# A layer norm, attention-free mixing and FP6 kernel: statistics of tile 3 on VectorE, and new orders in the first three steps

### What does this kernel compute?

```python
xn = _layernorm(x)                       # no scale or shift
h = _layer_norm(xn, gamma, beta)
keys = h @ Wk.T + bk
values = h @ Wv.T + bv
key_att = keys @ Wka.T + bka
keys_weight = exp(key_att / sqrt(256))
keys_weight = keys_weight / cumsum(keys_weight, axis=1)
pooled_keys = cumsum(keys_weight * keys, axis=1)
xq, xs = _mx_quantize(xn)                # blocks of 32, grid FP6 e2m3
wq, ws = _mx_quantize(weight)
out = x + pooled_keys * values + (xq * xs) @ (wq * ws).T + bias
```

### What was edited?

ScalarE no longer takes the statistics of tile 3; VectorE does in step 0. Tile 0 is loaded ahead of Wk. ScalarE normalises tile 2 earlier in step 0 and makes the guess of the inverse root there, and writes the bias rows in step 1; in steps 1 and 2 the orders change, and step 2 opens with the exponentials. VectorE finds the block maxima and scales of tiles 2 and 3 one step earlier and refines the root in step 0. GpSimd makes value times pooled ahead of q in step 2. The wait values follow the new counts.

```diff
--- before.py
+++ after.py
@@ -309,8 +309,8 @@
                 sp.dma_start(dst[:], src.rearrange("(h p) k -> p h k", p=P)).then_inc(done, 16)
 
             rows_in(wka_nat, wka, s_wka)
+            load(0, 0, 0)
             rows_in(w_nat[KEY], wk, s_w[KEY])
-            load(0, 0, 0)
             for row, src in ((gamma_row, gamma), (beta_row, beta)):
                 sp.dma_start(row[:], src.rearrange("(a d) -> a d", a=1).broadcast_to((P, D))).then_inc(s_ln, 16)
             rows_in(w_nat[FFN], wf, s_w[FFN])
@@ -747,7 +747,6 @@
                     weight(0)
                     weight(1)
                     d_high()
-                    early_sums(3)
                     z_high_turned(0)
                     z_high_turned(1)
                     high(KEY, F[1])
@@ -755,29 +754,26 @@
                     high(VAL, G[3])
                     log_sum(1)
                     sum_beta(VAL, 4)
+                    normalise(0)
+                    normalise(1)
                     share(0)
+                    normalise(2)
+                    normalise(3)
                     take_keys(0)
-                    early_means(3, 5)
                     high(FFN, F[1])
                     share(1)
-                    normalise(0)
-                    normalise(1)
-                    normalise(2)
-                    normalise(3)
+                    z_high()
                     take_keys(1)
-                    z_high()
-                    early_squares(3, 6)
-                    early_variances(3, 7)
-                    bias_high()
+                    guess()
                 if k == 1:
                     weight(0)
+                    take_keys(0)
                     weight(1)
-                    take_keys(0)
-                    guess(1)
+                    bias_high()
                     log_sum(0)
                     take_keys(1)
+                    share(0)
                     d_high()
-                    share(0)
                     log_sum(1)
                     take_value()
                     normalise(0)
@@ -787,21 +783,21 @@
                     normalise(3)
                     z_high()
                 if k == 2:
-                    d_high()
                     weight(0)
                     weight(1)
+                    d_high()
                     log_sum(0)
                     take_keys(0)
+                    share(0)
                     guess(1)
-                    share(0)
                     take_keys(1)
                     log_sum(1)
                     share(1)
+                    take_value()
                     normalise(0)
                     normalise(1)
                     normalise(2)
                     normalise(3)
-                    take_value()
                     z_high()
                 if k > 2:
                     d_high()
@@ -945,7 +941,14 @@
                     d_low(0)
                     quantise()
                     dequantise()
-                if k > 1:
+                if k == 2:
+                    weigh_keys()
+                    z_low(1)
+                    d_low(0)
+                    attend()
+                    quantise()
+                    dequantise()
+                if k > 2:
                     weigh_keys()
                     z_low(1)
                     d_low(0)
@@ -1079,7 +1082,7 @@
                         return
                     q, r = (t, t) if t is not None else (n + AHEAD, (k + AHEAD) % GROUP)
                     if t is not None or k == 2:
-                        wait(dve, bn_done, J * (q + 1 if q < 2 else q - 1))
+                        wait(dve, bn_done, J * (q + 1 if q < 2 else q))
                     for j in range(J):
                         dve.bn_aggr(mean_var[:, r % GROUP, j, :], bn[:, r % GROUP, j, :]).then_inc(aggr_done, 1)
 
@@ -1094,10 +1097,10 @@
                         c = groups_before(n, k)
                         if which == 0:
                             if k <= 0:
-                                wait(dve, aggr_done, J * (min(k, -1) + 3))
-                                wait(dve, early_taken, k + 2)
+                                wait(dve, aggr_done, J * (k + 3))
+                                wait(dve, early_taken, min(k + 2, 1))
                             else:
-                                wait(dve, aggr_done, J * (n + AHEAD - 1))
+                                wait(dve, aggr_done, J * (n + AHEAD))
                             wait(dve, lnr_done, c)
                             dve.tensor_scalar(rad[:, 0, lo:hi], mean_var[:, lo:hi, :, 1], LN_EPS, None, ALU.add).then_inc(rad_step, 1)
                         else:
@@ -1138,7 +1141,7 @@
                 def sum_weights(h):
                     if runs(n, 0):
                         if h == 0 and k > 2 and runs(n, AHEAD):
-                            wait(dve, bn_done, J * (n + AHEAD - 1))
+                            wait(dve, bn_done, J * (n + AHEAD))
                         wait(dve, w_done, 2 * n + 1 + h)
                         wait(dve, share_done, 2 * (n - 2) + 1 + h)
                         dve.tensor_tensor_scan(sums[:, k % 2, h], w[:, k % 2, h], zeros, 0.0, ALU.add, ALU.add).then_inc(sum_done, 1)
@@ -1236,36 +1239,41 @@
                     low(KEY, F[1])
                     subtract_log(0)
                     low(VAL, G[3])
+                    block_max(1)
                     subtract_log(1)
-                    block_max(1)
                     block_scale(0, 1)
+                    tile_stats(3)
+                    block_scale(1, 1)
                     low(FFN, F[1])
-                    block_scale(1, 1)
+                    block_scale(2, 1)
+                    tile_mean_var(3)
                     value_coefs()
-                    block_scale(2, 1)
-                    take_early(3)
-                    tile_stats(4)
                     radicand(0)
                     radicand(1)
                     halve()
-                    tile_mean_var(4)
+                    block_max()
+                    block_scale(0)
+                    for s in range(5):
+                        refine(s)
+                    block_scale(1)
+                    tile_stats(4)
+                    block_scale(2)
                 if k == 1:
                     sum_weights(0)
+                    pool_keys(0)
                     sum_weights(1)
-                    pool_keys(0)
                     subtract_log(0)
-                    for s in range(5):
-                        refine(s, 1)
                     pool_keys(1)
                     subtract_log(1)
                     attend()
-                    block_max(1)
-                    block_scale(0, 1)
+                    tile_mean_var(4)
                     tile_stats(5)
-                    block_scale(1, 1)
+                    tile_stats(6)
                     tile_mean_var(5)
-                    block_scale(2, 1)
-                    tile_stats(6)
+                    block_max()
+                    block_scale(0)
+                    block_scale(1)
+                    block_scale(2)
                     tile_stats(7)
                     tile_mean_var(6)
                     tile_mean_var(7)
```

### Where does the old version spend its time?

How to read it: one execution, slowest core, us unless ns; L and a number is a source line. 1 busy time by engine, 2 the same in 40 slices (tenths; PEclk the granted TensorE clock), 3 DMA queues, 4 the chain that set the end, 5 groups by cost and what they waited for, 6 DMA issues and landing times.

```text
span 430.2 us, 7815 instructions
## 1 busy us (share of the span) xinstructions
PE 395.9 (92%) x2293; PEld 234.5 (54%) x2293; DVE 382.9 (89%) x785; ACT 334.8 (78%) x551; POOL 380.1 (88%) x215
## 2 busy tenths in 40 slices
PE   4449866799999999999999999999999999999996
PEld 3324433466656555555656665565555666666564
DVE  2995989699999999999999999999999998888675
ACT  1877946588888888889788888888889888888650
POOL 1696584999999999999999999999999999999952
PEclk9977898699999999999999999999999999999999
DMA  7904248367897787777778887777765566867642
GB/s 215 282 28 100 49 98 193 99 161 187 196 171 182 155 180 185 171 177 178 177 182 195 193 195 157 163 174 181 177 170 131 129 137 146 148 146 149 146 100 98
DMA packets 165396, 67.76 MB, mean 157 GB/s; under 512 B 131200, under 2 KB 165376, under 8 KB 165376
## 3 DMA queue, kind: packets, MB, share of 16 engines
q1 hardware_dynamic: 165376, 67.52, 67.8%
HBM read 18.22 MB, written 16.78 MB: 81 GB/s over the span
## 4 chain that ended last, share of the span: by engine, by line
PE 81%; issue 0%; POOL 0%; DVE 0%; DVEq 0%; POOLq 0%
PE product L455 15%; PE product L454 15%; PE product L456 15%; PE result_bank L495 7%; PE result_bank L472 6%; PE result_bank L474 6%; PE result_bank L473 6%; PE turned L455 3%; PE turned L456 3%; PE result_bank L466 3%; PE turned L454 3%; POOL attn L922 0%; DVE xs L1173 0%; DVEq L76 0%; POOL xd L895 0%
## 5 line engine op out<-in xcount | busy, mean ns | idle before, releaser
L454 PE MATMUL product<-z_turned,w_hi 128*128 128x512 f16 x320 | 123.1, 385 | 11.7 <-ACT keys L651 6.4
L455 PE MATMUL product<-z_turned,w_hi 128*128 128x512 f16 x320 | 123.3, 385 | 0.0
L456 PE MATMUL product<-z_turned,w_lo 128*128 128x512 f16 x320 | 123.0, 384 | 0.0
L1144 DVE TENSOR_TENSOR_SCAN sums<-w,zero_bank 128x512 f32<-128x512 f32 x64 | 77.2, 1208 | 1.6 <-ACT w L642 1.6
L1158 DVE TENSOR_TENSOR_SCAN pooled<-keys,zero_bank 128x512 f32<-128x512 f32 x64 | 76.8, 1201 | 0.1
L914 POOL TENSOR_TENSOR keys<-keys,w 128x1024 f32<-128x1024 f32 x32 | 75.8, 2370 | 0.0
L882 POOL TENSOR_TENSOR q<-z,q_mul 128x1024 fp8e4<-128x1024 f32 x32 | 61.5, 1922 | 14.3 <-DVE q_back L1197 14.3
L642 ACT ACTIVATE w<-product,att_bias,att_scale 128x512 f32<-128x512 f32 x64 | 49.4, 777 | 28.8 <-PE product L456 27.3
L702 ACT ACTIVATE z<-xs,z_bias,rs 128x256 f32 (+1 forms) x124 | 69.3, 588 | 2.5 <-DVE z_bias L1131 2.5
L472 PE MATMUL result_bank<-w_hi,d_turned 128*128 128x256 f16 x256 | 70.4, 275 | 0.0
L473 PE MATMUL result_bank<-w_hi,d_turned 128*128 128x256 f16 x256 | 70.3, 275 | 0.0
(11 more groups left out here) (119 smaller groups left out, 663.5 us busy)
## 6 DMA issues: line engine op xcount, KB each, us to landing
xs<-in_L_attn_hidden_states SPq DMA_DIRECT2D x32, 512.0 KB, 4.6
result<-xs SPq DMA_DIRECT2D x31, 512.0 KB, 4.8
d_turned<-d_parts SPq DMA_TRANSPOSE x32, 4.7
result<-xs SPq DMA_DIRECT2D x2, 256.0 KB, 2.2
z_turned<-z_parts SPq DMA_TRANSPOSE x30, 4.4
wka_nat<-in_L_attn_Wka SPq DMA_DIRECT2D x1, 256.0 KB, 2.9
w_nat<-in_L_attn_Wk SPq DMA_DIRECT2D x1, 256.0 KB, 3.1
w_nat<-in_L_ffn_weight SPq DMA_DIRECT2D x1, 256.0 KB, 7.5
```

The source lines that it names most:

```text
L454: pe.matmul(bank[:], w_hi[m][:, f, rows], turned[:, 0, :, f], start=(f == 0), stop=False)
L455: pe.matmul(bank[:], w_hi[m][:, f, rows], turned[:, 1, :, f], start=False, stop=False)
L456: last = pe.matmul(bank[:], w_lo[m][:, f, rows], turned[:, 0, :, f], start=False, stop=(f == H - 1))
L1144: dve.tensor_tensor_scan(sums[:, k % 2, h], w[:, k % 2, h], zeros, 0.0, ALU.add, ALU.add).then_inc(sum_done, 1)
```

### What were the times without the change?

| | us |
|---|---|
| median of 3 runs (lowest, highest) | 432.75 (431.64, 433.83) |
| profiled execution, own time | 431.99 |
| its span | 430.2 |
| TensorE busy | 395.9 (92%) |
| VectorE busy | 382.9 (89%) |
| GpSimd busy | 380.1 (88%) |
| ScalarE busy | 334.8 (78%) |

### What happened to the run time?

Faster: a run takes 1.4% less time than it did.

| | before | changed |
|---|---|---|
| median, us (lowest to highest, runs) | 433.19 (431.64 to 433.83, 4) | 426.77 (425.58 to 427.72, 4) |
| span of the profiled execution, us | 430.2 | 424.4 |
| TensorE busy, us | 395.9 | 393.6 |
| VectorE busy, us | 382.9 | 385.7 |
| ScalarE busy, us | 334.8 | 331.2 |

The ratio of after to before is 0.9856, with a 95% interval of 0.9818 to 0.9893: 6.2 us less, counted from 432.75 us, the median of the first three executions of the kernel before (with the fourth it is 433.19). A second comparison of the same two kernels gave 426.28 against 432.70 us and a ratio of 0.9865 (0.9834 to 0.9896).

The account below looks back on a forecast made before the run. TensorE was taken to bound the kernel past its first tiles; ramp terms of 5.6, 2.1, 1.5 and 0.8 us sum to 10, held by GpSimd to 6, with the start 7, giving 425.5 us, range 422.5 to 430.

Parts of the forecast that it names:

- The kernel is bound by TensorE past its first tiles, so only idle time of the ramp counts: TensorE is busy all 300 us from 120 to 420 us; only its idle time between 20 and 95 us counts.
- The wait of 5.6 us for attn goes: Turn-back at 78.17 us: with attn ahead of q and scales a step earlier, TensorE's 5.6 us wait goes.
- Pooled was complete at 70.1 us, so attn could end near 70: GpSimd's attn before the turn-back at 78.17: pooled was complete at 70.1 us, so attn could end near 70.
- The wait of 2.1 us for the keys of tile 1 goes: Ramp: without tile 3's squares ScalarE takes tile 1's keys before TensorE asks, removing the shorter wait, 2.1 us.
- 1.5 of the 4.3 us for the keys of tile 2 go by the exponentials first: Step 2: with exponentials ahead of ScalarE's 5.21 us idle for xd, VectorE's scans limit; some 1.5 of 4.3 us go.
- The earlier load of tile 0 gives 0.8 us: Start of the kernel: the earlier load of tile 0 gives perhaps 0.8 us.
- TensorE gains 10 us, GpSimd holds it to 6, with the start 7: Ramp: TensorE's terms sum to 10 us; GpSimd's stream and the next turn-back come 6 us earlier, with the start 7.
- the cap: Ramp: GpSimd still has q and xd after attn, about 1.9 us each, so its stream comes only 6 us earlier.
- the sum: Ramp: TensorE's waits for attn and keys plus the earlier load of tile 0, 10 us together.

### Why the forecast of 425.5 us held, and where its account did not

The main cause of the measured 6.2 us: VectorE makes the block maxima and scales of tile 3 a step earlier, so GpSimd no longer stands idle for 5.67 us ahead of q in step 2. Added alone to the kernel before, this took it to 428.1 us, a ratio of 0.9889 (95% interval 0.9858 to 0.9920), and q of tile 3 started without a wait. The whole change reached 0.9856 and 0.9865 in two comparisons; so all else in it is worth 1.0 to 1.4 us net, and as the intervals overlap that size is not settled. The other parts without GpSimd's new order are worth more: with that order put back, the changed kernel stood at 0.9823 (0.9796 to 0.9851), some 2.9 us below the early scales alone and clear of their interval. Which of them bring this was tested only in part. In the changed kernel GpSimd's new order hides the same idle time a second time: with only the scales late again it took 428.0 us, with only the order put back 425.4, with both put back 431.8.

- "The kernel is bound by TensorE past its first tiles, so only idle time of the ramp counts": the first half is right. From 120 us on TensorE is gapless in both kernels, and the turn-back of step 5 moved by 6.0 us, which is what the span lost within 0.2 us. But only 3.5 of these are idle time. The other 2.5 are the same 295 matmuls at a higher granted clock (0.93 instead of 0.87), a term that the forecast did not have. Some 2.0 of them lie behind the wait of 5.60 us for attn: the turn-back and six products after it took 4.15 us at a granted clock of 0.52, and the same list a step later 2.17 us at 1.00.
- "The wait of 5.6 us for attn goes": it went; the turn-back of step 3 moved from 78.17 to 70.45 us with no wait. But the forecast made it rest on attn ahead of q together with the early scales, and this step failed: the new order was not needed. With GpSimd's old order put back into the changed kernel that turn-back still started at 70.8 us and the kernel took 425.4 us, 1 us or so less than with the new order. (With the scales late and the new order kept it also started at 70.8 us, and the kernel took 428.0.) Once the scales are early, q and xd fit into the time in which pooled is made (GpSimd idles 2.88 us there in the changed kernel), and attn ends at 70.6 us behind them.
- "Pooled was complete at 70.1 us, so attn could end near 70": the step looked at one of attn's two inputs. The other, the value, was complete only at 72.61 + 0.67 = 73.3 us in the kernel before, behind the normalisation (ScalarE's line below). The change moves it ahead of the normalisation, and the forecast did not see that this was needed. In the kernel before with scales and order changed but the value where it was, attn waited 6.37 us for it and the kernel took 431.4 us; with the value moved back alone in the changed kernel it took 430.4 us.

```profile
72.61 0.67 ACT L658 ACTIVATE val<-product,val_bias 128x512 f32<-128x512 f32 x1
```

- "The wait of 2.1 us for the keys of tile 1 goes": it is gone from the trace, and 1.94 us of it come back at the next turn-back, which waits for GpSimd's attn of tile 0. That started at 51.98 us after, 52.13 before: it had waited for pooled, now for the value of tile 0, because ScalarE first waits 1.57 us for VectorE's sums and then does the share, d_high and a logarithm. So of the 2.1 us TensorE kept 1.2 (this turn-back moved from 54.56 to 53.40 us), and spent them in its next wait, for the keys of tile 2, where it arrived 1.1 us sooner. The turn-back is where two lists join, and the later of them, GpSimd's attn, had hardly moved. What the freed ScalarE and VectorE did bring came by another way: with the statistics of tile 3 back on ScalarE the ramp was 2.1 us longer in the trace (428.5 us, 0.9 us by the ratios, whose intervals overlap), as the value of tile 0 came later still and GpSimd waited 7.46 us for it instead of 5.07.
- "1.5 of the 4.3 us for the keys of tile 2 go by the exponentials first": those keys' product started at 63.19 instead of 65.09 us, 1.9 us earlier; the wait itself shrank only from 4.32 to 3.54 us, as TensorE also came 1.1 us sooner. The timeline of ScalarE shows the exponentials at 55.41 us, in its former gap, and d_high at 59.30; VectorE's wait of 1.57 us for them, ahead of its scans, is gone. In the kernel before with early scales alone, where ScalarE's order is the old one, TensorE still waited 4.61 us for these keys. The size fits; no run had the order of ScalarE alone, so the cause is argued.

```profile
55.41 1.43 ACT L642 ACTIVATE w<-product,att_bias,att_scale 128x512 f32<-128x512 f32 x2
59.30 1.06 ACT L603 ACTIVATE d_parts<-xd 128x1024 f16<-128x1024 f32 x1 [2.46 <-POOL xd L891]
...
67.33 0.67 ACT L658 ACTIVATE val<-product,val_bias 128x512 f32<-128x512 f32 x1
69.11 2.08 ACT L702 ACTIVATE z<-xs,z_bias,rs 128x256 f32<-128x256 f32 x4 [1.11 <-DVE z_bias L1134]
```

- "The earlier load of tile 0 gives 0.8 us": no gain is to be seen from it. VectorE and TensorE in the changed kernel, first 16 us:

```profile
5.08 1.41 DVE L1078 BATCH_NORM_STATS2 bn<-xs 128x6 f32<-128x256 f32 x4 [4.20 <-DMA xs<-in_L_attn_hidden_states]
...
11.45 0.69 DVE L1007 TENSOR_TENSOR w_gamma<-product,gamma_row 128x512 f32<-128x512 f32 x1 [2.71 <-PE product L431]
```

```profile
7.59 3.75 PE L431 MATMUL product<-w_nat,wka_t 128*128 128x256 f32 x8 [2.81 <-DMA w_nat<-in_L_attn_Wk]
```

Tile 0 is there 3.4 us sooner (its statistics start at 5.08 instead of 8.44 us), but Wk comes later, TensorE waits 2.81 us for it, and the rows of the attention weights start at 11.45 instead of 12.02 us. By the first product of the keys, 33.22 against 33.27 us, nothing is left. The load order was not undone in a run of its own, and that product started anywhere from 32.99 to 34.58 us in the traces with tile 0 loaded first and from 33.27 to 34.88 us in the others, so an effect under a microsecond could not be seen.

- "TensorE gains 10 us, GpSimd holds it to 6, with the start 7": the 10 us were wrong, and the cap was the good part of the forecast. Of TensorE's waits 8.5 us went (5.6 for attn, 2.1 and 0.8 for keys), but 4.9 us came up in three new ones (1.94 us for the attn of tile 0, 1.80 for the keys of tile 3, 1.20 for the attn of tile 2), so 3.5 us of idle time were gained. The turn-back of step 4 waited 1.20 us for GpSimd's attn and was 6.2 us earlier, near the 6 us of the cap. That the total fitted is in part luck: the sum had no term for the clock, which came to 2.5 us, and credited GpSimd's new order, which took about one us away.

### What carries over to other kernels?

Before crediting a reordering, list all inputs of the operation that is moved forward and the time each is complete: an engine that runs its list in order passes the wait for the latest one on to everything behind it (here q stood ready behind attn's wait of 6.37 us for the value). When an engine idles ahead of an operation, look first at making its input earlier, and only then at swapping in other work; a swap hides the same idle time but can add a wait of its own. Test parts by adding them alone to the old kernel as well as by removing them: two parts that each could be removed for little cost 4.9 us together (431.8 us with both put back), and one of them alone brought most of the gain (428.1 us on the kernel before).

### What did the runs show of the hardware?

The start of the ramp varies between traces by more than some of the effects sought (the first product of the keys started from 32.99 to 34.88 us), and TensorE's clock has a part in it. Stretches of the changed kernel, then of the one with both the early scales and GpSimd's order put back (length; busy us and count of TensorE, its weight loads, VectorE, ScalarE and GpSimd; granted clock; DMA share; GB/s):

```profile
27.00:30.00 3.00, 2.26 (x16) 1.57 (x16) 2.97 (x5) 1.68 (x3) 2.98 (x3) 1.00 0.00 0
```

```profile
27.00:30.00 3.00, 2.79 (x11) 1.99 (x12) 2.86 (x8) 1.70 (x3) 1.65 (x2) 0.50 0.00 0
```

In the second the granted clock stood at 0.50, the lower of the two levels (1.2 GHz); the four transposes of z took 1.11 instead of 0.66 us, and the first product of the keys started at 34.55 instead of 33.22 us. The clock is not all of it: in the kernel before with scales, order and value changed, these transposes took 1.12 us too, but they began at 25.87 us and the product at 33.37.

In the kernel before, matmuls of 512 columns started 0.43 us apart (79.91, 80.33, 80.76) right after the wait of 5.60 us and the turn-back behind it, and 0.22 us apart from 82.32 us on. The Trainium skill (TensorE: Matmul & The Clock Gate, section "Wait — 56ns, not 53.3ns?") gives 426.7 ns between such starts at the lower clock and 215.7 ns at the higher; the trace agrees. A turn-back and the six products behind it, after that wait and then a step later, where TensorE had been busy without a gap:

```profile
78.17:82.32 4.15, 4.15 (x15) 2.56 (x16) 2.99 (x3) 1.37 (x3) 4.15 (x2) 0.52 0.01 4
91.84:94.01 2.17, 2.17 (x15) 1.45 (x14) 1.89 (x4) 1.76 (x3) 2.17 (x2) 1.00 0.22 78
```

After the wait of 5.60 us the same work thus took 2.0 us longer.

The clock column is not always to be trusted over a few microseconds. In the run with the scales alone it says 1.00 for 27 to 30 us, while four transposes there take 1.11 us, as they do at 0.50 above:

```profile
27.00:30.00 3.00, 2.45 (x9) 1.66 (x10) 2.86 (x8) 3.00 (x11) 1.65 (x3) 1.00 0.00 0
```

```profile
28.65 1.11 PE L447 MATMUL result_bank<-ident,z 128*128 128x128 f32 x4
```
